# GpSimd's order in an attention stage: splitting the next maxima before adding the tokens

## The chip, the cores and the metric

The kernel runs on one core of a Trainium2 chip. The metric is the device time of one execution in microseconds; lower is better. A change counts as faster or slower here when it moves the time by more than 0.2%.

## The reference

The whole kernel is two attentions and two mixtures of experts, each added to its input. The change lies in the second attention: 16 batches of 1024 tokens, 16 heads of 16 dimensions.

```python
qkv = x @ w_qkv.T * hid ** (-0.5)
...
scores = jnp.einsum('bhqd,bhkd->bhqk', q, k) * d ** (-0.5)
attn = jax.nn.softmax(scores, axis=-1) * (s / np.sqrt(s - 1.0))
out = jnp.einsum('bhqk,bhkd->bhqd', attn, v) * s ** (-0.5)
out = jnp.transpose(out, (0, 2, 1, 3)).reshape(b, s, hid)
return out @ w_o.T * hid ** (-0.5)
```

Its result is added to its own input, the tokens: `x = x + attn_b(layernorm(x))`.

## The kernel before

The attention stage goes through 128 pairs of heads. TensorE computes the scores of a pair twice: with the queries on the partitions, so that VectorE finds each query's maximum, one to two pairs ahead, and then with the keys on the partitions, where two extra rows of the query tile subtract that maximum and ScalarE takes the exponentials. To fill the two rows, the maxima are transposed by TensorE, negated by ScalarE (`take_max`, at step 19 of 32), split by GpSimd into a high and a low part (`split_max`), and laid into the query tile by four transfers (`load_max`); the first scores by key of the next pair wait for all four. From the tenth pair on, every pair also projects 128 finished tokens of an earlier batch; ScalarE scales them (`scale_y`, at step 24), GpSimd adds the tokens (`add_x`) and they are stored. Each engine runs its own instructions in the order in which the program lists them, so on GpSimd a wait in one function holds up those behind it.

Of the kernel before, what the change touches and what calls it, by code (L numbers as in the profile page):

```python
# [44 lines left out]
def after(eng, sem, value):  # L45

    if isinstance(value, int) and value <= 0:
        return
    eng.wait_ge(sem, value)
# [1429 lines left out]
def attention_stage(nc, T, stage, x, qk, v, ot, rd, woT, out):  # L1479
# [19 lines left out]
    with ExitStack() as ctx:  # L1499
# [79 lines left out]
        def there(p, end=NP):  # L1579

            return not (isinstance(p, int) and p >= end)

        def first(p):

            return isinstance(p, int) and p <= 0

        def batches(pair):

            for b in range(B):
                for pb in range(PB):  # L1590
                    pair(b * PB + pb, pb, b)
# [5 lines left out]
        def turn_of(pp, pb, b, n):  # L1597

            return b * 2 + (pb + n) // 4

        def turned_unit(pp, pb):

            return pp - 4, (pb + 4) % 8 // 4, pb % 4

        def out_unit(pp, pb, b):

            return pp - 9, (b - 1, pb - 1) if pb > 0 else (b - 2, PB - 1)

        def has_turned(pp):

            return not (isinstance(pp, int) and pp < 4)

        def has_out(pp):

            return not (isinstance(pp, int) and pp < 9)
# [128 lines left out]
        @block.gpsimd  # L1744
        def _(pool):
            for j in range(4):
                nc.gpsimd.memset(K[j][96:128, :].bitcast(F32), 1.0).then_inc(ones_ready[1], 1)

            def split_max(p, j, turn_before):

                s = j % 2
                pool.wait_ge(nm_ready, p + 1)
                after(pool, max_loaded[(j + 2) % 4], turn_before * 64)
                T.settle(pool)
                nc.gpsimd.tensor_copy(nm_hi[s][:], nm[s][:]).then_inc(nm_hi_ready, 1)
                pool.wait_ge(nm_hi_ready, p + 1)
                nc.gpsimd.tensor_tensor(nm_lo[s][:], nm[s][:], nm_hi[s][:].bitcast(F32), ALU.subtract).then_inc(nm_lo_ready, 1)

            def split_out(u, slot, k, m, b):

                span = slice(256 * m, 256 * m + 256)
                pool.wait_ge(unit_loaded[slot], 32 * (u // 2 + 1))
                T.settle(pool)
                after(pool, xo_lo_ready, u - 1)
                T.settle(pool)
                nc.gpsimd.tensor_tensor(oT[slot][:], raw[slot][:], den[slot][:], ALU.mult).then_inc(ofT_ready, 1)
                pool.wait_ge(ofT_ready, u + 1)
                T.settle(pool)
                after(pool, wo_done, PB * (b - 1) + 2 * m + 2)
                T.settle(pool)  # L1770
                nc.gpsimd.tensor_copy(oT_hi[:, k, span], oT[slot][:]).then_inc(xo_hi_ready, 1)
                pool.wait_ge(xo_hi_ready, u + 1)
                T.settle(pool)
                nc.gpsimd.tensor_tensor(oT_lo[:, k, span], oT[slot][:], oT_hi[:, k, span].bitcast(F32), ALU.subtract).then_inc(xo_lo_ready, 1)

            def add_x(u, b, n):
                pool.wait_ge(x_loaded[n], 16 * b + 16)
                T.settle(pool)
                pool.wait_ge(y_scaled, u + 1)
                T.settle(pool)  # L1780
                nc.gpsimd.tensor_tensor(Y[n][:], Y[n][:], X[n][:], ALU.add).then_inc(y_ready, 1)  # L1781

            split_max(0, 0, 0)

            def pair(pp, pb, b):
                if has_out(pp):
                    u, (ub, n) = out_unit(pp, pb, b)
                    add_x(u, ub, n)
                if there(pp + 1):
                    split_max(pp + 1, (pb + 1) % 4, turn_of(pp, pb, b, -1) + 1 if not first(pp) else 0)  # L1790
                if has_turned(pp):
                    u, k, m = turned_unit(pp, pb)
                    split_out(u, pb % 2, k, m, b if pb >= 4 else b - 1)
            batches(pair)
            add_x(NP - 9, B - 2, PB - 1)

# [286 lines left out]
```

## Time and profile before

| | before |
|---|---|
| time, median of 3 runs | 5760.89 us (5759.59 to 5766.38) |
| profiled execution | 5759.09 us, span 5757.4 us |
| TensorE matmul busy | 5259.2 us, 91% |
| VectorE busy | 4489.9 us, 78% |
| ScalarE busy | 3623.3 us, 63% |
| GpSimd busy | 1560.4 us, 27% |
| mean granted TensorE clock | 0.968 of full |

Busy time is the time in which an engine had an instruction under way, over all stages. The attention stage is about half of the span. An idle time in the profile stands with the instruction that ended it and with what released that instruction.

### The profile page before, as it was taken

To read this page: it belongs to the slowest core of one execution; us is meant where nothing else is said; L and a number is where in the kernel's file an instruction comes from. 1 tells how busy PE (TensorE), PEld (TensorE's weight loads), DVE (VectorE), ACT (ScalarE), POOL (GpSimd) and SP (SyncE) were. 2 spreads that over 40 slices of the span, in tenths; PEclk is the share of its full clock that TensorE was granted. 3 is DMA by queue.
4 is the path that set the end of the run, shared out by engine and by line. 5 is a ranking of instruction groups with operands and counts; after the bars stand their busy time and mean duration, and the time that the engine had idled before them with its cause. 6 is when DMAs were issued, how large, how long until landed. Compare 5 with 4: busy or idle time off the path is not lost. (4 is left out here: it accounts for less than half of the span.)

```text
span 5757.4 us, 134545 instructions
## 1 busy us (share of the span) xinstructions
PE 5259.2 (91%) x49324; PEld 3523.1 (61%) x49324; DVE 4489.9 (78%) x8920; ACT 3623.3 (63%) x6690; POOL 1560.4 (27%) x2072
## 2 busy tenths in 40 slices
PE   7999668999989989999999999999999996799999
PEld 6777457999988834444444444444444444699998
DVE  7888686555547699899899999899999985755554
ACT  6777553333325468888888888788888885433332
POOL 4565454333320001111111111111111114533332
PEclk9999878999999979999999999999999998999999
DMA  2222492222229933233233322323322323222221
GB/s 74 81 83 77 137 258 71 90 87 86 87 83 334 326 79 83 82 84 84 82 84 83 85 81 83 85 78 84 88 81 78 88 74 114 77 88 91 95 88 49
DMA packets 460826, 582.06 MB, mean 101 GB/s; under 512 B 89426, under 2 KB 339676, under 8 KB 454248
## 3 DMA queue, kind: packets, MB, share of 16 engines
q1 hardware_dynamic: 434696, 510.71, 29.6%
q0 software_dynamic: 24576, 64.56, 3.4%
q8 instruction: 264, 4.33, 0.3%
q10 hardware_dynamic: 1120, 1.07, 0.1%
q14 instruction: 170, 1.39, 0.1%
HBM read 372.15 MB, written 220.19 MB: 103 GB/s over the span
## 5 line engine op out<-in xcount | busy, mean ns | idle before, releaser
L1815 ACT ACTIVATE at_p<-at_psE 128x512 f32<-128x512 f32 x4096 | 2143.5, 600 | 450.3 <-PE at_psE L1948 396.3
L1860 DVE TENSOR_REDUCE at_best<-at_psM 128x1 f32<-128x512 f32 x3328 | 2049.4, 679 | 28.5 <-PE at_psM L1922 19.9
L1948 PE MATMUL at_psE<-at_q,at_k 50*128 50x512 f32 x4096 | 1331.3, 443 | 177.9 <-DMA at_q<-at_nm_lo 175.7
L1922 PE MATMUL at_psM<-at_k,at_q 48*128 48x512 f32 x4096 | 1333.6, 444 | 21.5 <-DMA at_k<-scratch_qk 16.9
L1958 PE MATMUL at_psO<-at_p,at_v 128*17 128x256 f32 x16384 | 1174.3, 388 | 1.8
L1948 PEld LDWEIGHTS at_psE<-at_q,at_k 50*128 50x128 f32 x4096 | 655.9, 187 | 608.0 <-ACT at_p L1815 291.4
L1122 ACT ACTIVATE e_h_hi<-e_psH 128x512 fp32r<-128x512 f32 x512 | 306.7, 599 | 913.3 <-PE e_psH L90 913.3
L1922 PEld LDWEIGHTS at_psM<-at_k,at_q 48*128 48x128 f32 x4096 | 646.1, 188 | 300.1 <-DVE at_best L1860 149.5
L1196 DVE SCALAR_TENSOR_TENSOR e_h_lo<-e_psH,e_h_hi 128x512 fp32r<-128x512 f32 x512 | 354.2, 692 | 588.6 <-ACT e_h_hi L1122 588.6
L1958 PEld LDWEIGHTS at_psO<-at_p,at_v 128*17 128x17 f32 x16384 | 348.0, 96 | 573.3 <-issue 308.3
L1855 DVE TENSOR_REDUCE at_best<-at_psM 128x2 f32<-128x1024 f32 x384 | 469.4, 1223 | 189.7 <-PE at_psM L1922 189.4
L90 PE MATMUL e_psE<-e_w_hi,e_h_hi 128*128 128x256 f32 x2048 | 582.6, 284 | 0.0
L90 PE MATMUL e_psE<-e_w_hi,e_h_lo 128*128 128x256 f32 x2048 | 579.7, 283 | 0.0
L90 PE MATMUL e_psE<-e_w_lo,e_h_hi 128*128 128x256 f32 x2048 | 579.4, 283 | 0.0
L1781 POOL TENSOR_TENSOR at_y<-at_y,at_x 128x256 f32<-128x256 f32 x120 | 87.7, 731 | 1567.7 <-ACT at_y L1826 1567.7
L90 PE MATMUL e_psH<-e_xhi,e_w_hi 128*128 128x512 f32 x1024 | 406.8, 397 | 4.7 <-DVE e_xlo L1163 4.7
L90 PE MATMUL e_psH<-e_xlo,e_w_hi 128*128 128x512 f32 x1024 | 406.1, 397 | 0.0
L90 PEld LDWEIGHTS e_psE<-e_w_hi,e_h_hi 128*128 128x128 f32 x2048 | 391.4, 191 | 20.3 <-DVE e_h_lo L1196 0.8
L90 PEld LDWEIGHTS e_psE<-e_w_lo,e_h_hi 128*128 128x128 f32 x2048 | 391.4, 191 | 17.5
L90 PE MATMUL e_psH<-e_xhi,e_w_lo 128*128 128x512 f32 x1024 | 400.0, 391 | 0.0
L90 PEld LDWEIGHTS e_psE<-e_w_hi,e_h_lo 128*128 128x128 f32 x2048 | 391.2, 191 | 0.0
L258 POOL COPY a_pt<-a_pc 32x512 f32<-32x512 f32 x384 | 236.0, 615 | 113.5 <-PE a_psO L541 32.8
(209 smaller groups left out, 8298.3 us busy)
## 6 DMA issues: line engine op xcount, KB each, us to landing
e_w_raw<-in_w SPq DMA_DIRECT2D x64, 1024.0 KB
at_q<-scratch_qk SPq DMA_DIRECT2D x768, 64.0 KB, 2.8
at_k<-scratch_qk SPq DMA_DIRECT2D x756, 64.0 KB, 2.3
scratch_qk<-cp_qkh SPq DMA_DIRECT2D x64, 512.0 KB, 4.2
scratch_qk<-cp_qkl SPq DMA_DIRECT2D x64, 512.0 KB, 4.9
scratch_ot<-at_oT SPq DMA_DIRECT2D x128, 256.0 KB, 2.6
scratch_v<-cp_va SPq DMA_DIRECT2D x32, 544.0 KB, 5.9
at_v<-scratch_v SPq DMA_DIRECT2D x126, 136.0 KB, 2.6
```

Of the source, the lines that this page charges most:

```text
L90: last = nc.tensor.matmul(out, a, b, start=start and n == 0, stop=stop and n == len(products) - 1, **kw)
L258: nc.gpsimd.tensor_copy(PT[b][r, :, r], PC[b][r, :, :]).then_inc(pt_ready, 1)
L1122: nc.scalar.activation(h_hi[f % 2][:], psH[f % 2][:, 0:G], ACT.Relu).then_inc(h_hi_ready, 1)
L1196: nc.vector.scalar_tensor_tensor(out=h_lo[f % 2][:], in0=psH[f % 2][:, 0:G], scalar=0.0, in1=h_hi[f % 2][:].bitcast(F32), op0=ALU.max, op1 ...
L1781: nc.gpsimd.tensor_tensor(Y[n][:], Y[n][:], X[n][:], ALU.add).then_inc(y_ready, 1)
L1815: nc.scalar.activation(P[:, u, :], bank(pp, u), ACT.Exp, scale=HD ** -0.5).then_inc(p_ready, 1)
L1855: nc.vector.reduce_max(best[j % 2][:, h, :, qt], psM[:, 2 * h:2 * h + 2, :], AX_X).then_inc(m_taken, 1)
L1860: nc.vector.reduce_max(best[j % 2][:, h, a:a + 1, qt], psM[:, bank:bank + 1, :], AX_X).then_inc(m_taken, 1)
L1922: nc.tensor.matmul(psM[:, bank, :], Q[j][r, 128 * qt:128 * qt + 128], K[j][r, 512 * h:512 * h + 512], start=True, stop=True).then_inc(m_do ...
L1948: nc.tensor.matmul(bank(pp, u), K[j][r, 128 * kc:128 * kc + 128], Q[j][r, 512 * half:512 * half + 512], start=True, stop=True).then_inc(e_ ...
L1958: last = nc.tensor.matmul(psO[32 * q:32 * q + HD + 1, 256 * a:256 * a + 256], V[j][:, kc // 4, a, kc % 4, :], P[:, 4 * kc + 2 * (q // 2) + ...
```

## The change

In GpSimd's loop over pairs, the split of the next pair's maxima now stands ahead of the addition of the tokens. Both functions, and every wait in them, are as before.

```diff
             def pair(pp, pb, b):
+                if there(pp + 1):
+                    split_max(pp + 1, (pb + 1) % 4, turn_of(pp, pb, b, -1) + 1 if not first(pp) else 0)
                 if has_out(pp):
                     u, (ub, n) = out_unit(pp, pb, b)
                     add_x(u, ub, n)
-                if there(pp + 1):
-                    split_max(pp + 1, (pb + 1) % 4, turn_of(pp, pb, b, -1) + 1 if not first(pp) else 0)
                 if has_turned(pp):
                     u, k, m = turned_unit(pp, pb)
                     split_out(u, pb % 2, k, m, b if pb >= 4 else b - 1)
```

## Rows read from the trace of the kernel before

**Rows 1.** Groups by line: two rows of 2600:4500 us, then one of 2110:2240 us.

```profile
L1815 ACT ACTIVATE at_p<-at_psE 128x512 f32<-128x512 f32 x2846 | 1489.3, 600 | 320.2 <-PE at_psE L1948 282.5
...
L1948 PE MATMUL at_psE<-at_q,at_k 50*128 50x512 f32 x2848 | 921.8, 441 | 129.3 <-DMA at_q<-at_nm_lo 129.2
...
L1815 ACT ACTIVATE at_p<-at_psE 128x512 f32<-128x512 f32 x214 | 112.2, 600 | 13.8 <-PE at_psE L1948 10.9
```

**Rows 2.** Timeline about 3000 us: start us, us, what [idle before, releaser].

```profile
2995.79 0.27 ACT L1809 ACTIVATE at_nm<-at_psE 16x128 f32<-16x128 f32 x1
...
2999.42 0.73 POOL L1781 TENSOR_TENSOR at_y<-at_y,at_x 128x256 f32<-128x256 f32 x1 [17.18 <-ACT at_y L1826]
3000.09 0.28 POOL L1755 CAST at_nm_hi<-at_nm 16x128 fp32r<-16x128 f32 x1
...
3004.85 0.49 PE L1948 MATMUL at_psE<-at_q,at_k 50*128 50x512 f32 x1 [1.38 <-DMA at_q<-at_nm_lo]
```

**Rows 3.** Engines' busy time by windows, in the early pairs.

```profile
core 0: us, PE busy (x) PEld busy (x) DVE busy (x) ACT busy (x) POOL busy (x), PEclk, DMA share, GB/s
...
2110.00:2240.00 130.00, 128.27 (x1293) 56.70 (x1291) 129.32 (x210) 115.72 (x228) 13.70 (x29) 1.00 0.27 74
```

## The prediction

> In the attention stage every engine stops once per pair of heads. The first scores of a pair need the split maxima in rows of the queries, which four small transfers put there. TensorE stood idle for these transfers for 129.3 us in 88.9 pairs (2846 exponentials, 32 to a pair), which is 1.45 us a pair [rows 1]. It is the only large idle time of that matmul, and behind it ScalarE and VectorE run dry.
>
> The chain shows why the transfers are late. The negated maxima were finished at 2995.79 + 0.27 = 2996.06 us, but GpSimd first waited 17.18 us for the scaled output, added the tokens from 2999.42 us and began to split only at 3000.09 us; TensorE was released at 3004.85 us, 4.76 us after the split began, having waited 1.38 us [rows 2]. The change moves the split about 4.0 us earlier. The transfers then land about 4.0 - 1.4 = 2.6 us before TensorE asks, so the whole wait goes. The add still begins when the output is scaled, since the split takes well under the 3 us until then; nothing else moves.
>
> What a pair costs without the wait can be read from the pairs ahead of the tenth, in which there is no output to add and the split waits for nothing: 214 exponentials in 130 us are 19.4 us a pair, with VectorE busy for 129.32 of 130 us [rows 1, 3]. Later pairs take 1900 / 88.9 = 21.4 us. They also hold the projection, so the early pairs are a floor, and the gain per pair lies between 1.45 and about 1.95 us; I take 1.6, as VectorE should fill most of what is freed. With 118 pairs touched this is 189 us: 5760.9 - 189 = 5572 us.
>
> The strongest way to the other side: the wait was slack that hid another one, and TensorE, with the projection among its work, stands as long for VectorE's and ScalarE's banks as it now stands for the transfers, which leaves about 5760 us.
>
> I predict 5572 us, between 5535 and 5605, with a chance of 0.96 for faster by over 0.2%, 0.03 for within 0.2% and 0.01 for slower.

## The result and the profile after

| | before | after |
|---|---|---|
| time, median of 4 runs each | 5760.24 us | 5567.53 us (5557.89 to 5570.74) |
| ratio to before, 95% interval | | 0.9661 (0.9644 to 0.9677) |
| profiled span | 5757.4 us | 5565.0 us |
| mean granted TensorE clock | 0.968 | 0.974 |

The kernel is faster by 192.7 us, 3.4%. First the groups by line of the changed kernel, 2600 to 4400 us:

```profile
L1815 ACT ACTIVATE at_p<-at_psE 128x512 f32<-128x512 f32 x2913 | 1523.3, 601 | 183.6 <-PE at_psE L1948 144.5
...
L1948 PE MATMUL at_psE<-at_q,at_k 50*128 50x512 f32 x2913 | 932.2, 436 | 17.5 <-DMA at_q<-at_nm_lo 17.5
...
L1855 DVE TENSOR_REDUCE at_best<-at_psM 128x2 f32<-128x1024 f32 x273 | 333.6, 1222 | 18.3 <-PE at_psM L1922 18.3
```

The second row answers to [rows 1]: 129.3 us of idle time in 88.9 pairs have become 17.5 us in 2913 / 32 = 91.0 pairs. A pair takes 1800 / 91.0 = 19.8 us, where it took 21.4. The third row is VectorE's, which ran dry behind TensorE's wait; in the kernel before, 2600 to 4500 us, it read:

```profile
L1855 DVE TENSOR_REDUCE at_best<-at_psM 128x2 f32<-128x1024 f32 x267 | 326.5, 1223 | 141.7 <-PE at_psM L1922 141.4
```

The timeline answers to [rows 2], at a pair of the changed kernel:

```profile
2996.91 0.27 ACT L1809 ACTIVATE at_nm<-at_psE 16x128 f32<-16x128 f32 x1
...
2997.37 0.28 POOL L1755 CAST at_nm_hi<-at_nm 16x128 fp32r<-16x128 f32 x1 [13.34 <-ACT at_nm L1809]
...
3000.30 0.63 SPq L1650 DMA_DIRECT2D at_q<-at_nm_lo  x1
...
3000.55 0.74 POOL L1781 TENSOR_TENSOR at_y<-at_y,at_x 128x256 f32<-128x256 f32 x1 [2.37 <-ACT at_y L1826]
...
3004.52 0.50 PE L1948 MATMUL at_psE<-at_q,at_k 50*128 50x512 f32 x1
```

The split begins 0.2 us behind the maxima (2997.18 to 2997.37) instead of 4.0 us, the fourth transfer is issued before the addition begins, and TensorE's first scores by key at 3004.52 us carry no wait for it. The addition still begins right behind the scaled output (2999.99 + 0.38 us).

The length of a pair is read from one negation of the maxima (L1809) to the next. An ordinary pair, and the one pair in eight that is longer, in the changed kernel, by windows (the columns are those of [rows 3]):

```profile
2522.47:2541.97 19.50, 19.48 (x201) 9.22 (x201) 19.39 (x32) 17.67 (x37) 2.15 (x4) 1.00 0.29 78
2541.97:2563.04 21.07, 19.53 (x201) 9.18 (x201) 19.41 (x32) 17.68 (x37) 4.35 (x8) 1.00 0.34 90
```

And in the kernel before, an ordinary pair and two of the longer ones:

```profile
2546.62:2567.55 20.93, 19.55 (x201) 9.19 (x201) 19.42 (x32) 17.68 (x36) 2.10 (x4) 1.00 0.25 72
2567.55:2590.88 23.33, 21.13 (x201) 9.67 (x201) 19.58 (x32) 17.69 (x37) 4.35 (x8) 0.93 0.33 87
3938.52:3960.32 21.80, 19.57 (x201) 9.21 (x201) 19.42 (x32) 17.69 (x37) 4.37 (x8) 1.00 0.30 84
```

An ordinary pair went from 20.95 to 19.50 us (most of them within 0.03 us of it, the window above is 20.93), and VectorE is now busy for 19.39 of its 19.50 us. The last two rows are the same place in a batch at two clocks: 21.80 us at the full granted clock, 23.33 us where the mean clock was 0.93.

Why one pair in eight is still late, shows in GpSimd's timeline of the changed kernel:

```profile
2861.53 0.40 POOL L1771 CAST at_oT_hi<-at_ofT 128x256 fp32r<-128x256 f32 x1 [17.62 <-PE at_psE L90]
2862.11 0.73 POOL L1774 TENSOR_TENSOR at_oT_lo<-at_ofT,at_oT_hi 128x256 fp32r<-128x256 f32 x1 [0.18 <-POOL at_oT_hi L1771]
2862.78 0.28 POOL L1755 CAST at_nm_hi<-at_nm 16x128 fp32r<-16x128 f32 x1
...
2867.53 0.50 PE L1948 MATMUL at_psE<-at_q,at_k 50*128 50x512 f32 x1 [1.53 <-DMA at_q<-at_nm_lo]
```

There the function ahead of both, `split_out`, waits 17.62 us for the projection that still reads its buffer; the split of the maxima comes late whichever order follows, and TensorE waits 1.53 us. In the kernel before, the addition did not wait in such a pair, but its own work stood ahead of the split, and TensorE waited 2.20 us:

```profile
2572.03 0.75 POOL L1781 TENSOR_TENSOR at_y<-at_y,at_x 128x256 f32<-128x256 f32 x1
2572.70 0.28 POOL L1755 CAST at_nm_hi<-at_nm 16x128 fp32r<-16x128 f32 x1
...
2577.45 0.49 PE L1948 MATMUL at_psE<-at_q,at_k 50*128 50x512 f32 x1 [2.20 <-DMA at_q<-at_nm_lo]
```

### The profile page after: what moved, and what is told of

It reads as the page before. It is cut to its first block and busy times, and to the rows that moved or that the text cites. A ratio compares the mean times of both kernels' runs of the same rounds, so it can differ in the third digit from the quotient of the medians.

```text
span 5565.0 us, 134545 instructions
## 1 busy us (share of the span) xinstructions
PE 5221.0 (94%) x49324; PEld 3514.6 (63%) x49324; DVE 4482.6 (81%) x8920; ACT 3620.3 (65%) x6690; POOL 1563.4 (28%) x2072
## 5 line engine op out<-in xcount | busy, mean ns | idle before, releaser
L1948 PE MATMUL at_psE<-at_q,at_k 50*128 50x512 f32 x4096 | 1317.4, 439 | 26.3 <-DMA at_q<-at_nm_lo 24.2
L1958 PE MATMUL at_psO<-at_p,at_v 128*17 128x256 f32 x16384 | 1159.1, 383 | 1.9
L1755 POOL CAST at_nm_hi<-at_nm 16x128 fp32r<-16x128 f32 x128 | 35.8, 280 | 1354.6 <-ACT at_nm L1809 1354.6
```

The lines of the kernel that those rows point to most:

```text
L1948: nc.tensor.matmul(bank(pp, u), K[j][r, 128 * kc:128 * kc + 128], Q[j][r, 512 * half:512 * half + 512], start=True, stop=True).then_inc(e_ ...
L1958: last = nc.tensor.matmul(psO[32 * q:32 * q + HD + 1, 256 * a:256 * a + 256], V[j][:, kc // 4, a, kc % 4, :], P[:, 4 * kc + 2 * (q // 2) + ...
```

## The experiments

The theory: TensorE waits for the four transfers, so the time goes by the start of the split, and the change took away GpSimd's wait for the scaled output ahead of it. The rivals: the addition's own work or place made the difference; or part of the gain is TensorE's clock. The ratios are to runs of the kernel before on the same chip, median 5750.05 us.

### The wait put back, the addition left where the change put it

```diff
+                if has_out(pp):
+                    pool.wait_ge(y_scaled, pp - 8)
+                    T.settle(pool)
                 if there(pp + 1):
                     split_max(...)
```

> The changed kernel, but with GpSimd waiting for the scaled output ahead of the split again; the addition itself stays behind the split. Theory (what counts is when the split starts, as TensorE waits for its transfers): in an ordinary pair of the changed kernel the last transfer should land about 1.8 us after its issue at 3000.30 us, at 3002.1 us, and TensorE asks at 4504.52 - 1500 = 3004.52 us, a slack of 2.4 us. The wait moves the split from 2997.37 to about 3000.55 us, 3.2 us later, so TensorE should stand idle for about 0.8 us in seven pairs of eight, 103 of 118: about 80 us more than the changed kernel's 5567.5 us, 5635 to 5670 us. Rival (the gain is that the addition's own 0.73 us no longer stands ahead of the split, or that its traffic falls elsewhere): about 5567 us, as the addition stays where the change put it.

Measured: 5668.62 us, ratio 0.9838 (0.9806 to 0.9870). (The 4504.52 - 1500 of that text is 3004.52 us, where TensorE begins the scores by key in the row of the timeline above.) The row of its scores by key, 2600 to 4400 us:

```profile
L1951 PE MATMUL at_psE<-at_q,at_k 50*128 50x512 f32 x2789 | 895.8, 437 | 79.5 <-DMA at_q<-at_nm_lo 79.5
```

79.5 us in 2789 / 32 = 87.2 pairs are 0.91 us a pair, and an ordinary pair takes 20.39 us, 0.89 more than in the changed kernel. The wait alone brings back about half of what the change gave; the rival's 5567 us is out. The rest of the way to 20.95 us, 0.56 us, fits the addition's 0.73 us, which in the kernel before stands between the wait and the split; no run put that alone back.

### The old order, with an addition that has nothing to wait for

```diff
+                if has_out(pp - 1):
+                    add_x(pp - 10, (pp - 10) // PB, (pp - 10) % PB)
                 if there(pp + 1):
                     split_max(...)
-                if has_out(pp):
-                    ...
-                    add_x(u, ub, n)
```

> The order of the kernel before, with the addition ahead of the split, but of the tokens whose output was scaled one pair earlier, so that its wait has long been met; the stores of the output move a pair later with it. Theory (the wait for the scaled output held the split up, not the order or the work): as the changed kernel, 5567 us, or up to 11 us more because the addition's 0.73 us stands ahead of a late split in one pair of eight (15 of 118): 5560 to 5590 us. Rival (the order itself, the addition's work ahead of the split): about 5760 us, as before the change.

(The diff shows GpSimd's part; the stores of the output move a pair later with it.) Measured: 5575.03 us, ratio 0.9682 (0.9654 to 0.9710), which can't be told from the changed kernel's 0.9661. Ordinary pairs take 19.50 us, as there. So in an ordinary pair the order as such is worth nothing; the wait inside `add_x` was. In the one pair in eight the order does count, as the split is late there anyway: 11 of these 14 pairs take 23.3 us with a lowered clock and three take 21.8 at the full one, instead of 21.1 in the changed kernel. A pair of each kind:

```profile
2379.13:2402.43 23.30, 21.07 (x201) 9.63 (x201) 19.59 (x32) 17.69 (x37) 5.05 (x9) 0.93 0.31 83
3018.82:3040.59 21.77, 19.55 (x201) 9.17 (x201) 19.44 (x32) 17.69 (x36) 5.04 (x9) 1.00 0.29 81
```

### The changed kernel with the split held by unused work

```diff
                 T.settle(pool)
+                if p >= 10:
+                    ...
+                    for i in range(5):
+                        nc.gpsimd.tensor_tensor(idle[i][:]..., T.ident[:]..., T.ident[:]..., ALU.add).then_inc(idled, 1)
                 nc.gpsimd.tensor_copy(nm_hi[s][:], nm[s][:])
```

> The changed kernel with five unused additions of 128x256, about 0.73 us each, between the arrival of the negated maxima and the split: the split comes about 3.65 us later, and nothing waits for the output. Theory (only the lateness of the split counts): 3.65 - 2.4 = 1.25 us of idle TensorE in 103 pairs, 129 us, and the whole 3.65 us in the 15 pairs that have no slack, 55 us, on 5567.5 us: about 5750 us, 5720 to 5790 us. Rival (the wait for the output, or what else the old order did, is what cost the time): about 5567 us, as that wait stays behind the split.

Measured: 5675.80 us, ratio 0.9858 (0.9829 to 0.9886), below the range expected, and far from the rival's 5567 us. The timeline says why:

```profile
3000.61 2.89 POOL L1759 TENSOR_TENSOR at_idle<-ident 128x256 f32<-128x256 f32 x5 [13.45 <-ACT at_nm L1816]
...
3003.45 0.28 POOL L1762 CAST at_nm_hi<-at_nm 16x128 fp32r<-16x128 f32 x1
...
3008.17 0.50 PE L1955 MATMUL at_psE<-at_q,at_k 50*128 50x512 f32 x1 [0.36 <-DMA at_q<-at_nm_lo]
```

The five additions took 2.89 us, not 3.65. Of a hold of 2.9 us, an ordinary pair (19.94 us) paid 0.44 us: the first 2.4 us or so are free, which is the slack that was expected. The pairs without slack, one in eight, took about 26.3 us, 5.2 more than in the changed kernel: the hold of 2.9 us and a clock that was lowered in all fourteen. Ordinary pairs, 103 x 0.44 = 45 us, and the fourteen long ones, 14 x 5.2 = 73 us, make the 5567.5 us about 5686 us; 5675.8 were measured, on a chip where the kernel before is 10 us faster, too.

### The kernel before with TensorE given something to do in its wait

```diff
+                wait_for_bank(pp, u)
                 if u == 0:
+                    if pp >= 10:
+                        for _ in range(4):
+                            nc.tensor.transpose(bank(pp, u)[:, 0:128], T.ident[:], T.ident[:])
                     pe.wait_ge(max_loaded[j], (turn + 1) * 64)
-                wait_for_bank(pp, u)
```

> The kernel before, with four unused transposes of the identity on TensorE, about 0.28 us each, where it waits for the maxima, into the bank that the awaited scores then overwrite. The transfers are as late as before, but TensorE's idle time is shorter by about 1 us. In the trace of the kernel before, stalls of 1.36 us left the granted clock at full, while after those of 2.2 to 3.0 us, about one pair in eight, it fell and matmuls took 0.79 instead of 0.50 us. Theory (part of the gain is the clock: busy matmul time fell by 38 us, from 5259.2 to 5221.0 us, at the same number of matmuls): the falls of the clock go or become rarer, and the kernel takes 5720 to 5745 us. Rival (the falls of the clock lie off the path, the gain is the wait alone): 5755 to 5770 us.

Measured: 5742.40 us, ratio 0.9979 (0.9960 to 0.9999). The four transposes filled less of the wait than thought:

```profile
3019.70 0.66 PE L1947 MATMUL at_psE<-ident 128*128 128x128 f32 x4
```

They took 0.66 us of it, and 14 of the 117 pairs still show a granted clock under full, where 17 did. The time lies in the range of the theory, but only because this chip's kernel before was faster, too; the ratio allows a gain of 0 to 23 us. As a test of the clock the run is inconclusive.

## Why the prediction was right, and where two of its steps missed

**The main cause: the split of the maxima no longer waits for the scaled output.** Forecast were 5572 us, between 5535 and 5605, from 5760.9; 5567.5 us were measured, 192.7 us less. TensorE's matmuls waited 175.7 us for the maxima's transfers in the whole kernel before, and 24.2 us after. With the old order but an addition that is one pair behind, and so has nothing to wait for, the kernel took 5575.0 us (ratio 0.9682 to before, against 0.9661 for the change): without the wait nearly the whole gain is there. With GpSimd's wait for the scaled output put back ahead of the split of the changed kernel, and nothing else, it took 5668.6 us (0.9838), so the wait alone takes about half of the gain back. In the kernel before, the addition's 0.73 us stood between this wait and the split and made it later still.

**The chain was read rightly.** The forecast moved the split 4.0 us earlier and let the transfers land 2.6 us before TensorE asks. In the changed kernel the split begins 0.2 us behind the maxima instead of 4.0, and the slack came out at about 2.4 us: with 2.89 us of unused work ahead of the split, an ordinary pair lost 0.44 us, and the kernel took 5675.8 us. (Ordinary are seven pairs in eight, most of which take the same time; the eighth comes below.) The Trainium skill, "PSUM — Partial Sum Buffer", section "Engine vs sequencer instructions", says that GpSimd's queue is strictly first in, first out; the trace agrees, since maxima that were ready at 2996.06 us were not touched before the addition that stood ahead of them had begun at 2999.42 us.

**The floor was read rightly, too.** Pairs ahead of the tenth, which have no output, take 19.42 us with VectorE busy nearly all of the time. (The split does wait there, but for its maxima alone.) Ordinary pairs now take 19.50 us, with VectorE busy for 19.39. The projection that they also hold costs next to nothing there. The way to no gain that was named, TensorE standing as long for banks instead, did not come: its weight loads for the scores by key waited 198.8 us for ScalarE in 91.0 pairs, 2.18 us a pair, where it had been 194.5 us in 88.9 pairs, 2.19.

**Missed: "so the whole wait goes".** In one pair of eight a part of it stays, and 22.1 of the 24.2 us that are left lie there. In these pairs GpSimd is held 17.6 us by another function, `split_out`, which prepares the input of the projection and stands ahead of addition and split in either order. TensorE's wait falls there from 2.2 to 1.5 us, since the addition's work no longer precedes the split. The prediction took all 118 pairs alike from one that it looked at.

**Missed: the gain of a pair, 1.6 us between a wait of 1.45 and 1.95 us down to the floor.** Both bounds are means over ordinary and longer pairs. In an ordinary pair TensorE's wait was about 1.37 us, and 20.95 - 19.42 = 1.53 us lay between the pair and the floor; it gained 1.45 us (20.95 to 19.50). The mean gain, 1.60 us (186.7 us over 117 pairs), came out at the forecast by luck, with a part that the forecast did not have: the traces show TensorE's clock lowered behind long waits in some pairs. From the negation of the maxima in pair 10, counted from 0, to that in pair 127 are 117 pairs, which took 2499.7 us before and 2313.0 us after, 186.7 us less:

| pairs | gain of each | sum |
|---|---|---|
| 103 ordinary places | 20.95 - 19.50 = 1.45 us | 149 us |
| 14 long places, at the full clock | 21.80 - 21.09 = 0.71 us | 10 us |
| 16 pairs fewer with a lowered clock (17, 11 of them at long places, then 1) | 23.33 - 21.80 = 1.53 us | 24 us |
| rest, such as transfers that land late in single pairs | | 3 us |

The second row was seen in a run, too: with the old order and an addition that does not wait, the long pairs took 21.8 us again where the clock was full. The third row is read from the traces. In that same run 11 long pairs had a lowered clock and took 23.3 us, the same 1.5 us more; but no run changed the clock alone. Four unused transposes in TensorE's wait, added to the kernel before, left 14 pairs with a lowered clock and gave a ratio of 0.9979 (0.9960 to 0.9999), which settles nothing. The other 6 us of the spans' difference of 192.4 us lie outside these pairs and are not explained; runs of the kernel before differ by 7 us among themselves.

## What to carry to other kernels

On an engine that runs its program in order, put the short work that others wait for ahead of work that itself waits, even if the latter is small: here 0.7 us of splitting stood behind a wait of 3 us. The wait in which TensorE and VectorE ran dry was worth its whole length in an ordinary pair, as the floor, VectorE's work, lay low enough; the pairs that lack the disputed step (here those before the tenth) showed that floor. A mean over pairs can mix several kinds, so look at the length of each before multiplying.

## What the runs showed of the hardware

TensorE's granted clock fell behind some of its stalls, and in this kernel the length of the stall alone does not tell behind which. In the kernel before, the usual stalls of 1.36 to 1.38 us in ordinary pairs left it at full. With one of 3.00 us it went to half, the lower of its two levels, from 3732.07 to 3738.90 us:

```profile
3733.07 0.79 PE L1948 MATMUL at_psE<-at_q,at_k 50*128 50x512 f32 x1 [3.00 <-DMA at_q<-at_nm_lo]
```

The same matmul takes 0.50 us behind a usual stall. Of the twelve stalls of 2.2 us nine were followed by a fall, three were not. And a stall of 2.73 us left the clock at full, while one of 1.73 us was followed by a fall; below, each with the 10 us behind it, in which TensorE was busy throughout (the columns of the windows: length, TensorE's busy time, its granted clock, DMA):

```profile
2876.74 0.50 PE L1948 MATMUL at_psE<-at_q,at_k 50*128 50x512 f32 x1 [2.73 <-DMA at_q<-at_nm_lo]
2876.74:2886.74 10.00, 10.00 (x108) 1.00 0.44 118
...
3557.87 0.71 PE L1948 MATMUL at_psE<-at_q,at_k 50*128 50x512 f32 x1 [1.73 <-DMA at_q<-at_nm_lo]
3557.87:3567.87 10.00, 10.00 (x94) 0.83 0.47 134
```

A pair with a stall of 2.2 us and a fall took 23.33 us, 2.38 us more than an ordinary one of 20.95: 0.85 us for the longer stall and 1.53 us for the clock. The Trainium skill, "TensorE: Matmul & The Clock Gate", section "What's actually happening", has the clock at 1.2 or 2.4 GHz, lower after idling; the trace agrees in kind, with 0.79 against 0.50 us. Busy matmul time of the whole kernel fell from 5259.2 to 5221.0 us at an equal number of matmuls (49324).

The time from a transfer's issue to TensorE's release is not constant: 1.81 us behind the last issue at 3003.04 us, but 3.44 us behind the one at 3729.63 us, in the same kernel. A slack of 2.4 us ahead of TensorE's request would cover that difference of 1.6 us, too; in the changed kernel TensorE waited for these transfers 15 times, against 116 before.
